# Rounding and clipping half of a chunk's input rows on GpSimd in the quantised gate and up products

## The edit

In every chunk but the first, ScalarE rounds only half 0, and VectorE clips only half 0. GpSimd rounds and clips half 1: for chunk 1 at the start, and for chunk c + 1 in its work on chunk c, between the multiplications of tiles 2 and 4. TensorE waits for both halves.

```diff
@@ ScalarE
                 def to_whole(c, k):
                     need(act, xq_ready, c - 1)
-                    nc.scalar.activation(whole[:, k, :, :], xn[:, bass.ds(c, 1), :, :].rearrange("p a k n -> p (a k) n"),
+                    nc.scalar.activation(whole[:, k, 0, :], xn[:, c, 0, :],
                                          ACT.Copy, scale=w["quant"][:, 1:2]).then_inc(rounded, 1)
@@ TensorE
                     pe.wait_ge(xq_ready, c + 1)
+                    need(pe, xq_ready_g, c)
@@ VectorE
                     need(v, up_ready, (c - 1) * MT)
-                    nc.vector.tensor_scalar(xq[:, k, :, :], whole[:, k, :, :], QMAX, -QMAX - 1,
+                    part = slice(0, KT if c == 0 else 1)
+                    nc.vector.tensor_scalar(xq[:, k, part, :], whole[:, k, part, :], QMAX, -QMAX - 1,
                                             ALU.min, ALU.max).then_inc(xq_ready, 1)
@@ GpSimd
+                def second_half(c, k):
+
+                    need(pool, up_ready, (c - 1) * MT)
+                    if c == 2:
+                        pool.wait_ge(xq_ready, 1)
+                    nc.gpsimd.tensor_scalar(whole[:, k, 1, :], xn[:, c, 1, :], w["quant"][:, 1:2], 1.0,
+                                            ALU.mult, ALU.mult).then_inc(rounded_g, 1)
+                    pool.wait_ge(rounded_g, c)
+                    nc.gpsimd.tensor_scalar(xq[:, k, 1, :], whole[:, k, 1, :], QMAX, -QMAX - 1,
+                                            ALU.min, ALU.max).then_inc(xq_ready_g, 1)
+
                 def body(c, k):
                     for i in OF_G:
                         pool.wait_ge(silu_ready, c * MT + i + 1)
                         pool.wait_ge(up_copied, c * len(OF_G) + OF_G.index(i) + 1)
                         nc.gpsimd.tensor_tensor(h_of(c, i), up[:, OF_G.index(i), :], silu[:, i, :], ALU.mult).then_inc(h_ready_g, 1)
+                        if i == 2 and c > 0 and live(c + 1):
+                            second_half(c + 1, 1 - k)
 
                 nc.gpsimd.memset(ones[:, :], 1.0).then_inc(ones_set, 1)
+                second_half(1, 1)
                 chunks(pool, body)
```

More of the change, by code:

```diff
@@ L1560, in ffn_in @@
         top = s.sb("top", [P, 1])
+        rounded_g, xq_ready_g = s.sem("rounded_g"), s.sem("xq_ready_g")
         names = ("rounded", "rounded_v", "xq_ready", "gate_ready", "up_ready", "silu_ready", "up_copied",
```

## The program it belongs to

```python
def _act_fake_quant(x, clip_factor):
    scale = jax.nn.sigmoid(clip_factor) * jnp.max(jnp.abs(x)) / QMAX
    return jnp.clip(_ste_round(x / scale), -QMAX - 1.0, QMAX) * scale
...
xq = _act_fake_quant(x, clip_x[0])
gate = jnp.einsum('bsh,ih->bsi', xq, _weight_fake_quant(w_gate))
up = jnp.einsum('bsh,ih->bsi', xq, _weight_fake_quant(w_up))
h = _act_fake_quant(jax.nn.silu(gate) * up, clip_down[0])
return jnp.einsum('bsi,hi->bsh', h, _weight_fake_quant(w_down))
```

## Where the time went without the edit

| | |
|---|---|
| time, median of 3 runs | 575.59 us (571.48 to 575.97) |
| the profiled execution: its own time, its span | 578.72 us, 576.9 us |
| mean granted TensorE clock (1 is 2.4 GHz) | 0.954 |
| busy over the span: PE, DVE, ACT, POOL | 88%, 74%, 63%, 29% |
| first and last matmul of the gate and up products start at | 490.3 us, 539.8 us |
| window 516 to 523 us: PE, DVE, ACT, POOL busy | 6.40, 6.75, 7.00, 3.77 us |
| granted clock in that window | 1.00 |
| the last largest value of the stage (L1703) starts at | 544.38 us |

### Its profile

The page is one execution under the profiler, slowest core; times in us unless marked ns, Lnnn a source line. Parts: engine busy times, 40 slices in busy tenths (PEclk is TensorE's granted clock), DMA queues, the critical chain, the costliest instruction groups (busy, mean ns, idle before and its releaser), DMA issues. The chain is left out here.

```text
span 576.9 us, 12083 instructions
## 1 busy us (share of the span) xinstructions
PE 507.5 (88%) x4504; PEld 352.8 (61%) x4510; DVE 426.0 (74%) x1012; ACT 360.8 (63%) x682; POOL 164.9 (29%) x205
## 2 busy tenths in 40 slices
PE   7887768799999999999998699999998665998797
PEld 3564535467888878788886467777777452333333
DVE  4997967757666586766764588888888177599877
ACT  0265974446464655646453467888889392899593
POOL 2000000090010101100000377777776065456300
PEclk9999977999999999999999989999999777899979
DMA  7760000003222232322210000000000000000024
GB/s 196 251 260 1 2 0 0 1 7 114 85 93 86 88 86 77 103 76 97 81 47 1 1 2 4 2 4 3 3 4 3 1 1 1 2 0 1 0 95 197
DMA packets 16554, 29.93 MB, mean 52 GB/s; under 512 B 4696, under 2 KB 4984, under 8 KB 16240
## 3 DMA queue, kind: packets, MB, share of 16 engines
q1 hardware_dynamic: 13312, 25.56, 13.2%
q10 hardware_dynamic: 3056, 3.56, 2.0%
q0 software_dynamic: 128, 0.03, 0.0%
HBM read 24.84 MB, written 4.31 MB: 51 GB/s over the span
## 5 line engine op out<-in xcount | busy, mean ns | idle before, releaser
L942 ACT ACTIVATE moe_high<-moe_act_h 128x512 fp32r<-128x512 f32 x64 | 40.4, 631 | 61.6 <-DVE moe_act_h L1024 60.5
L1313 POOL TENSOR_TENSOR att_probs<-att_probs,att_inv 128x512 f32<-128x512 f32 x64 | 67.7, 1088 | 32.9 <-DVE att_inv L1274 32.9
L1089 POOL COPY mask_pad<-gate_high 128x32 f32<-128x32 f32 x16 | 6.1, 410 | 214.9 <-POOLq L601 111.4
L1007 DVE TENSOR_TENSOR moe_low<-moe_act_h,moe_high 128x512 fp32r<-128x512 f32 x64 | 46.0, 719 | 26.5 <-ACT moe_high L942 25.4
L1024 DVE TENSOR_TENSOR moe_act_h<-moe_act_h,big 128x512 f32<-128x512 f32 x56 | 38.6, 688 | 19.9 <-ACT moe_act_h L953 19.9
L834 PE MATMUL moe_bank<-moe_high,w_high 128*128 128x512 f32 x128 | 51.3, 400 | 2.2 <-DVE moe_low L1007 2.0
L953 ACT ACTIVATE moe_act_h<-moe_bank,b 128x512 f32<-128x512 f32 x64 | 43.7, 683 | 12.2 <-PE moe_bank L805 12.0
L1344 ACT ACTIVATE att_probs_t<-att_bank 128x512 f32<-128x512 f32 x64 | 37.4, 610 | 21.1 <-PE att_bank L1201 21.1
L834 PE MATMUL moe_bank<-moe_high,w_low 128*128 128x512 f32 x128 | 50.3, 393 | 0.0
L834 PE MATMUL moe_bank<-moe_low,w_high 128*128 128x512 f32 x128 | 50.3, 393 | 0.0
L1643 PE MATMUL ffi_bank<-ffi_xq,gu_t 128*128 128x512 bf16 (+1 forms) x188 | 46.3, 392 | 3.8 <-DVE big L1668 3.3
(11 more groups left out here) (273 smaller groups left out, 1240.7 us busy)
## 6 DMA issues: line engine op xcount, KB each, us to landing
big<-gate_dram SPq DMA_DIRECT2D x56, 256.0 KB, 3.1
x_all<-in_x SPq DMA_DIRECT2D x8, 512.0 KB, 6.4
out<-ffo_y SPq DMA_DIRECT2D x8, 512.0 KB, 2.6
big<-in_w ACTq DMA_DIRECT2D x1, 1024.0 KB, 8.7
big<-in_w SPq DMA_DIRECT2D x1, 1024.0 KB, 9.7
big<-in_down ACTq DMA_DIRECT2D x1, 704.0 KB, 6.9
big<-in_gate ACTq DMA_DIRECT2D x1, 640.0 KB, 4.7
big<-in_up ACTq DMA_DIRECT2D x1, 640.0 KB, 5.9
```

What stands on the lines that cost most here:

```text
L942: nc.scalar.activation(high[:, n % 2, :], act_h[:, n % 2, :], ACT.Copy).then_inc(high_ready, 1)
L1007: nc.vector.tensor_tensor(low[:, n % 2, :], act_h[:, n % 2, :], high[:, n % 2, :].bitcast(F32), ALU.subtract).then_inc(low_ready, 1)
L1313: nc.gpsimd.tensor_tensor(part, part, bcast_last(inv[:, g, :], SEQ), ALU.mult).then_inc(norm_ready, 1)
```

## Measured

The kernel now needs 1.1% more time.

| | before | after |
|---|---|---|
| time, median of 4 runs each | 575.62 us | 583.06 us (578.68 to 584.46) |
| ratio after/before, 95% interval | | 1.0109 [1.0063, 1.0156] |
| the same in a second comparison, 11 runs before and 7 after | | 1.0125 [1.0074, 1.0176] |
| the profiled execution: its time, its span | 578.72, 576.9 us | 582.41, 580.6 us |
| the stretch: first rounding of the stage (L1624, now L1625) to last maximum (L1703, now L1706) | 488.17 to 544.38: 56.21 us | 489.98 to 550.13: 60.15 us |

The change is slower, by 1.09% with an interval that leaves out 0. "The stretch" is the part of the span that it touches; it grew by 3.94 us. The ratios leave out runs over 1.5% above the fastest of their kernel, which in the second comparison are three of the 11 before (581.40 to 582.43 us) and none after.

A forecast was written before the change was run, and what follows sets the result against it. It took ScalarE to bound the kernel before and a new ring of 6.9 us against 6.20 after: six transitions at +0.7, small give-backs against possibly longer GpSimd operations, +4.2 us, 579.8 us; 8 in 10 between 575.0 and 587.0.

The forecast's parts named there:

- a new ring of waits: Steady chunks: TensorE, ScalarE's copy, GpSimd's two multiplications, rounding and clipping, back to TensorE; 6.9 us against 6.20, +4.2 us in all.
- What bounds the kernel before: Steady chunks: ScalarE sets the pace of 6.20 us; with its rounding halved and nothing new holding, 5.7 to 5.8 us.
- The ring's length: From TensorE's start on a chunk to its next: 1.8, 0.2, 0.75, 0.15, 2.50, 1.4 and 0.1, put at 6.9 us.
- The number of turns: Transitions between chunks: six, each +0.7 us, +4.2 us; ScalarE's shorter first chunk gives back 0.5 before the ring begins.
- The last chunk: End of the stage: VectorE, with slack in place of a backlog, gives back a few tenths of a us more.
- The likeliest class: Whole kernel time: within 1% of before, chance 0.58; slower by over 1% 0.38, faster by over 1% 0.04.
- The clock: TensorE idling about 1.7 us per chunk: if its clock halves, eight matmuls take 3.6 us, total near 590; no chance given.
- GpSimd's load as a rival: Each chunk, stated with the experiments: GpSimd's 1.3 us added work itself slows it or VectorE, 6.7 us or more; no chance given.

## Afterwards

### Why the prediction was nearly right, and where it missed

It forecast 579.8 us, within 575.0 to 587.0, slower by 4.2 us through a new ring of waits; measured were 583.06 us, 1.09% slower, with the interval 0.63 to 1.56%.

- **The main cause** was named and is shown: with the change, GpSimd rounds and clips the next chunk's second half only behind its multiplications 1 and 2, and TensorE waits for that, so TensorE, ScalarE and GpSimd form a ring that takes 6.98 us per chunk where a chunk took 6.20. With the same two operations moved ahead of the multiplications, chunks came every 5.85 us in the mean, and from chunk 1 on the stage took 42.1 us instead of 48.9. With the same operations in the changed place but nobody waiting for them, chunks stayed at 6.19 us. With GpSimd's clip done twice, TensorE's starts lay 7.67 to 7.68 us apart where the clock held: the 0.70 us that the second clip adds to the ring showed in full.
- **What bounds the kernel before.** The forecast said that ScalarE did. Taking half of its rounding and of VectorE's clip away, with the second half left out, brought chunks from 6.20 to 5.8 us (forecast 5.7 to 5.8), or 2.0 us in all from chunk 1 on. Then VectorE and ScalarE were both busy for all 7.00 us of a window, so nothing more was to be had from ScalarE alone. As VectorE's clip was halved too, it is not shown that ScalarE alone set the 6.20: before the change it was busy for 7.00 of 7.00 us and VectorE for 6.75.
- **The ring's length** was put at 6.9 us; it measured 6.98, from one start of TensorE to the next. Of its terms, GpSimd's two operations were priced at 0.69 each and took 0.69 and 0.61; from TensorE's start to the first copy was put at 2.0 (its eight matmuls at 3.27/14 are 1.87, not the 1.8 that it added) and took 2.08; the hand-overs back were put at 0.1 and come to 0.29 (0.09, 0.09, 0.11). TensorE's standstill at each chunk was put at about 1.7 us and measured 1.52; with the forecast's own terms it is 6.9 - 24 x 0.23 = 1.4.
- **The number of turns** was taken as six at +0.7, +4.2 us. The transition into chunk 2 was not yet late: VectorE's first multiplication of that chunk came 1.28 us earlier after the stage's start than before the change, 0.85 us of it already in chunk 1, where the forecast gave back 0.5. In a second pair of traces it came 1.01 us earlier, 0.58 of it in chunk 1; part of the first chunk runs at half clock, for a time that differs from one execution to the next. From there to chunk 7 the kernel lost 34.81 - 30.34 = 4.47 us. That is more than five turns at 0.78, because the last distance before the change was only 5.54 us: ScalarE has no rounding left to do there.
- **The last chunk.** The forecast let it give back a few tenths, since VectorE would have slack. It took 0.75 us longer (8.17 us in place of 7.42 from its multiplication 0 to the last maximum): VectorE waits 0.65 us for a silu in front of multiplication 3, where it waited for nothing before the change. The sum is -1.28 + 4.47 + 0.75 = +3.94 us. The two multiplications, before and after:

```profile
539.40 0.73 DVE L1668 SCALAR_TENSOR_TENSOR big<-ffi_bank,out_scale,ffi_silu 128x512 f32<-128x512 f32 x1
```

```profile
545.14 0.75 DVE L1671 SCALAR_TENSOR_TENSOR big<-ffi_bank,out_scale,ffi_silu 128x512 f32<-128x512 f32 x1 [0.65 <-ACT ffi_silu L1616]
```

- **That the sum came close is partly luck.** The forecast's own terms, +4.2 for the ring, -0.5 and a few tenths given back, make about 3.4 us; it came back to +4.2 by letting GpSimd's two operations be longer than 0.69 each, and they took 0.69 and 0.61. The measured +3.94 has other parts: more given back at the start (1.28), more lost in the loop (4.47) and a loss in the last chunk (0.75) where a gain was forecast.
- **The step that missed is the size of the total.** The likeliest class was "within 1%", with 0.58; measured were +1.09%, and +1.25% in a second comparison. The stretch, from the stage's first rounding to its last maximum, explains 3.94 us (60.15 against 56.21) and, in a second pair of traces, 4.32 (59.79 against 55.47). The ratios stand for 6.3 to 7.2 us of 576, with intervals that begin at 3.6 and 4.3. The 2 to 3 us between shrink to less than 1 when executions of equal granted clock are compared: over all 82 executions with a clock on record, of the kernels before and after and of four variants, a straight line with one slope gives, as an estimate, 3.0 us for each 0.01 of mean clock, and at equal clock the change costs 4.7 us (standard error 0.5). The 11 executions after had a mean clock of 0.954, the 37 before 0.957. In the second comparison the means of all 18 executions lie 4.8 us apart (582.14 against 577.33). That the change itself lowers the clock is not shown: in both traces of the changed kernel the granted clock stayed at 1.00 from chunk 1 on, as in both of the kernel before. Nor is it ruled out for the executions without a trace.
- **The clock.** The forecast priced a fall of the granted clock, to half during the first eight matmuls of each chunk, at nearly 590 us in all. With 1.52 us of standstill in each chunk it did not fall in the two traces; with 2.22 us (GpSimd's clip done twice) the mean over a 7 us window fell to 0.76 in two chunks, at 1.1 us each.
- **GpSimd's load as a rival** cost nothing: with GpSimd doing the same two operations in the same place and nobody waiting for them, a chunk took 6.19 us against 6.20 without.

### What to carry to other kernels

Moving work to an engine with idle time pays only if the place in that engine's order is right. Draw the ring from the consumer's start back to the moved operation, add the durations with their hand-overs, and compare the sum with the present pace; if it is longer, put the moved work ahead of the engine's work on the current item instead of behind it. In this kernel that place brought 5.85 us per chunk instead of 6.98. When all engines fall below full in the window, as here (ScalarE 5.99, VectorE 5.84 and TensorE 5.48 of 7.00 us), look for such an order and not for a busy engine.

### What the runs showed of the hardware

VectorE's clip of 128x512 from int16 into bf16 took 0.27 to 0.28 us in the changed kernel from chunk 1 on. Where it began well within an instruction of GpSimd, it took longer and ended 0.14 or 0.15 us after that instruction did. With GpSimd's clip done twice, all five clips of VectorE that began within a 128x512 multiplication of GpSimd took 0.91 or 0.92 us; the one at 515.98 ended at 516.89, the multiplication at 516.74, and the multiplications took 1.33 to 1.42 us in place of 1.27. With GpSimd's operations early, the clip that began at 514.43, with GpSimd's rounding running until 514.66, took 0.36 us and ended at 514.80. So the clip behaves as if it waited for GpSimd's instruction to end. This fits the Trainium skill, GPSIMD Engine Reference, section 8 (Key points): the engine shares its SBUF interfaces with VectorE and contends with VectorE's instructions in a 2-port mode or with two SBUF inputs. No run here shows which mode the clip used. In the changed kernel as timed, the clips from chunk 1 on began at the end of GpSimd's multiplications or outside them and kept their 0.27 to 0.28 us, so the effect has no part in the 6.98 us. Only the first two clips of the stage, during GpSimd's first operations, took 0.53 us each (128x1024 and 128x512).

TensorE's granted clock fell from 2.4 to 1.2 GHz for part of a 7 us window after a standstill of 2.22 us behind a chunk's 24 matmuls, in two of the three chunks that such a standstill preceded (starts at 515.41 and 539.51); the third (531.83) went by at full clock.
